# First attention of a two-layer kernel: the value products of a step move to the middle of the step

## The chip, the cores and the metric

One Trainium2 chip, one core. The metric is the device time of one execution in microseconds, the median of three runs. A profiled execution comes on top of these, with its own time.

## The reference

Two adaLN layers on a sequence of 1024 tokens of width 256. The change touches the attention of the first layer alone (32 query heads, 8 key and value heads, head size 8):

```python
q = (X @ Wq).reshape(B, S, N_HEADS, HEAD_DIM).transpose(0, 2, 1, 3)
k = (X @ Wk).reshape(B, S, N_KV_HEADS, HEAD_DIM).transpose(0, 2, 1, 3)
v = (X @ Wv).reshape(B, S, N_KV_HEADS, HEAD_DIM).transpose(0, 2, 1, 3)
k = jnp.repeat(k, num_groups, axis=1)
v = jnp.repeat(v, num_groups, axis=1)
scores = jnp.einsum('bhqd,bhkd->bhqk', q, k) / np.sqrt(HEAD_DIM)
weights = jax.nn.softmax(scores, axis=-1)
out = jnp.einsum('bhqk,bhkd->bhqd', weights, v)
...
h = _layernorm(x, axis=-1) * (1 + ca) + sa
x = x + ga * _L0_attn_ref(h, L0_attn_Wq, L0_attn_Wk, L0_attn_Wv, L0_attn_Wo)
```

A mixture of 16 experts, a four-layer attention and a mixture of 64 experts follow. They are the longer part of the kernel.

## The kernel before

`attention0_heads` (L496) is one block in which TensorE (PE), ScalarE (ACT), VectorE (DVE) and GpSimd (POOL) each have a written program, joined by semaphores. The order of the work on every engine is the order of these programs; no scheduler changes it.

**Units and steps.** The work is 16 units (`UNITS`: 8 key heads, the queries in two halves of 512) of 8 steps (`STEPS`: 128 keys each). A unit computes four query heads. Scores are computed twice, once with queries on the partitions, for the maximum of each row, and once with keys on the partitions, for the exponentials.

**Maxima.** `max_blocks` (L691, matmul at L703) writes one or two blocks of 128 queries by 512 keys to PSUM, `find_max` (L888, reduce at L894) takes their row maxima on VectorE. A filling of one or two blocks is called an entry. Entries alternate between two places, banks 4 and 5 for two blocks and bank 6 for one, and `m_bank` (L630) makes entry n wait until the reduce of entry n-2 is over (`max_free`). The maxima run 42 blocks ahead of the steps, so that those of a unit are complete before it starts; each step takes up four blocks, which is two or three entries. From the last steps of unit 14 on there are none. `split_max` (L899) turns a unit's maxima into two addends for the scores, on VectorE, in step 5 of the unit before.

**Scores and exponentials.** `scores` (L707, matmul at L714) writes two heads (a pair) to a two-bank place, banks 0 and 1 or 2 and 3 in turn, after waiting that the exponential which read it last is done (`score_free`). ScalarE takes one exponential per pair (L869).

**Value products.** `values` (L719, matmul at L728) multiplies the exponentials of one step with the values: four matmuls of fp32, which the trace shows as eight records, each of them on 32 columns of the array. They run two steps late (`LAG`): step k of the program issues `values(u * STEPS + kt - LAG)`. All eight steps of a unit add up in one bank, `PVB`. `values_out` (L801) copies that bank out on ScalarE once the eighth is done (`o_out`), and the first value products of the next unit wait for this copy:

```python
pe.wait_ge(score_free, exps_done(u, kt))
if kt == 0 and u:
    pe.wait_ge(o_out, u)
```

Because of the lag the eighth value products of a unit stand in step 1 of the next, and the first of the next in step 2. On ScalarE the copy stands behind both exponentials of step 1 (L871).

**Extras.** At the start of some steps PE also spreads keys (`keys`, step 1 of some units), spreads a later unit's queries (`spread_q`, L676, step 3), turns the output of the unit before (`turn`, L737, step 4; VectorE reads it in `outputs`, L914), and makes the next unit's queries with their maxima (`spread_q_max`, L684 and L687, step 6). In unit 15 the transposes and products of the attention's output are issued from step 4 on (`ao.turn`, `ao.product`).

**The order within a step** is written out in PE's loop (L760 to L787): extras, first entry of maxima, scores of the first pair, second entry, scores of the second pair, output work in unit 15, value products, third entry if there is one. Matmuls of maxima and scores use 64 rows of the array each, upper or lower (`tile`), and the code chooses which of a pair's two comes first so that neighbours use different rows.

Of the kernel before, what the change touches and what calls it, by code (L numbers as in the profile page):

```python
# [495 lines left out]
def attention0_heads(nc, chip, att, norm, T_BANKS, M_BANKS):  # L496
# [4 lines left out]
    UNITS, STEPS = KV_HEADS * NH, NJ  # L501
# [3 lines left out]
    SLOTS, LAG = 4, 2  # L505
# [6 lines left out]
    with ExitStack() as ctx:  # L512
# [18 lines left out]
        def group_of(u):  # L531
            return u // NH, u % NH

        def head_of(pair, tile):

            return pair + 2 * tile

        def tile_rows(tile):

            return slice(tile * 2 * QUAD, (tile + 1) * 2 * QUAD)  # L540
# [67 lines left out]
        def turn_step(u):  # L608
            return TURN_LAST if u == UNITS - 1 else TURN_STEP

        def maxima_of(u):

            return max(n for x, (n, _) in m_place.items() if isinstance(x, int) and x // BLOCKS == u) + 1

        def exps_done(u, kt):

            return s_place[u, kt, 1][0] + 1

        @block.tensor
        def _(pe):  # L620
            def s_bank(key):

                n, slot, before, job = s_place[key]
                if before:
                    pe.wait_ge(score_free, before)
                if job:
                    pe.wait_ge(job_done, job)
                return SCORE_BANKS[slot]
# [34 lines left out]
            def keys(g):  # L663
                bank = s_bank(("rep", g))
                if g == 0:
                    pe.wait_ge(weights.r_ready, 1)
                    pe.wait_ge(job_done, NH)
                for half in range(NH):
                    last = nc.tensor.matmul(ps[:, bank + half, :], rk_r[:, g, :],
                                            qT[:, 4, half * HALF:(half + 1) * HALF], start=True, stop=True)  # L670
                last.then_inc(score_full, 1)

            def spread_q(u):
                g, qh = group_of(u)
                pe.wait_ge(job_done, NH + (g // 2) * NH + qh + 1)
                nc.tensor.matmul(ps[:, s_bank(("qa", u)), :], repq_r[:, g % 2, :],  # L676
                                 qT[:, g // 2, qh * HALF:(qh + 1) * HALF], start=True, stop=True)\
                    .then_inc(score_full, 1)

            def spread_q_max(u):  # L680
                g, qh = group_of(u)
                bank = s_bank(("qb", u))
                pe.wait_ge(m_ready, u + 1)
                nc.tensor.matmul(ps[:, bank, :], repq_r[:, g % 2, :], qT[:, g // 2, qh * HALF:(qh + 1) * HALF],  # L684
                                 start=True, stop=False)
                for q in range(4):
                    last = nc.tensor.matmul(ps[:, bank, q * P:(q + 1) * P], m4[:, u % 2, q, :], id_r[:],  # L687
                                            start=False, stop=(q == 3))
                last.then_inc(score_full, 1)

            def max_blocks(x):  # L691

                bank = m_bank(x)
                for i in range(m_place[x][1]):
                    u, p = divmod(x + i, BLOCKS)
                    g, qh = group_of(u)
                    j, pair, half, tile = p // BLOCKS_Q, p // (2 * NH) % 2, p // 2 % NH, p % 2
                    h, rows = head_of(pair, tile), tile_rows(tile)
                    if p == 0:
                        pe.wait_ge(score_free, s_place["qa", u][0] + 1)  # L700
                    if qh == 0 and j == 0 and half == 0:
                        pe.wait_ge(att.kk_done, g * GQ + 2 * pair + tile + 1)
                    last = nc.tensor.matmul(ps[:, bank + i, :], qa[rows, u % 2, j * P:(j + 1) * P],  # L703
                                            kk[g % 2][rows, h, half * HALF:(half + 1) * HALF], start=True, stop=True)
                last.then_inc(max_full, 1)

            def scores(u, kt, pair, first):  # L707

                bank = s_bank((u, kt, pair))
                if kt == 0 and pair == 0:  # L710
                    pe.wait_ge(score_free, s_place["qb", u][0] + 1)
                for tile in (first, 1 - first):
                    rows = tile_rows(tile)
                    last = nc.tensor.matmul(ps[:, bank + tile, :],  # L714
                                            kk[group_of(u)[0] % 2][rows, head_of(pair, tile), kt * P:(kt + 1) * P],
                                            qb[rows, u % 2, :], start=True, stop=True)
                last.then_inc(score_full, 1)

            def values(step):  # L719

                if step < 0:
                    return
                u, kt = divmod(step, STEPS)
# [3 lines that stand above are left out]
                for h in range(GQ):  # L727
                    last = nc.tensor.matmul(ps[h * QUAD:(h + 1) * QUAD, PVB, :], vall[:, group_of(u)[0], kt, :],  # L728
                                            probs[:, step % SLOTS, h, :], start=(kt == 0), stop=(kt == STEPS - 1),
                                            skip_group_check=True)  # L730
                last.then_inc(pv_mm, 1)

            def turn(u):
                pe.wait_ge(o_out, u + 1)
                bank = m_bank(("turn", u))
                for q in range(4):
                    last = nc.tensor.transpose(ps[:, bank, q * P:(q + 1) * P], ot[:, u % 2, q * P:(q + 1) * P],  # L737
                                               chip.ident[:])
                last.then_inc(max_full, 1)
# [20 lines left out]
            for u in range(UNITS):  # L760
                for kt in range(STEPS):
                    if kt == turn_step(u) and u:
                        turn(u - 1)
                    if kt == REP_STEP and ("rep", u // NH + 3) in s_place and u % NH == 0 and u // NH + 3 >= KREPS:
                        keys(u // NH + 3)
                    if kt == QA_STEP and u + 2 < UNITS:
                        spread_q(u + 2)
                    if kt == QB_STEP and u + 1 < UNITS:
                        spread_q_max(u + 1)
                    blocks = step_blocks[u, kt]  # L770
                    tile = 1
                    for x in blocks[0:1]:
                        max_blocks(x)
                        tile = (x + m_place[x][1] - 1) % 2
                    scores(u, kt, 0, 1 - tile)
                    for x in blocks[1:2]:
                        max_blocks(x)
                        tile = (x + m_place[x][1] - 1) % 2
                    scores(u, kt, 1, 1 - tile)
                    if u == UNITS - 1 and kt == OUT_TURN:  # L780
                        pe.wait_ge(max_free, m_place["turn", u - 1][0] + 1)
                        ao.turn(pe, 0, T_BANKS)
                    if u == UNITS - 1 and kt >= OUT_PRODUCTS:
                        ao.product(pe, 0, kt - OUT_PRODUCTS, M_BANKS)
                    values(u * STEPS + kt - LAG)
                    for x in blocks[2:]:
                        max_blocks(x)  # L787
            ao.done(pe, 0)
# [6 lines left out]
        def _(act):  # L795
            def keep_q(dst, kind, u):
                n, slot, _, _ = s_place[kind, u]
                act.wait_ge(score_full, n + 1)
                nc.scalar.activation(dst[:, u % 2, :], ps[:, SCORE_BANKS[slot], :], ACT.Copy).then_inc(score_free, 1)
# [7 lines left out]
            def keep_hi(k):  # L807

                n, slot, _, _ = s_place["job", k]
                act.wait_ge(score_full, n + 1)  # L810
                if k >= 2:
                    act.wait_ge(job_done, k - 1)
                nc.scalar.activation(hi[:, k % 2, :], ps[:, SCORE_BANKS[slot], :], ACT.Copy).then_inc(score_free, 1)
# [1604 lines left out]
```

## Time and profile before

| | us |
|---|---|
| median of 3 runs | 1128.55 |
| lowest and highest | 1123.95, 1129.16 |
| the profiled execution's own time | 1129.26 |
| its span, first to last instruction | 1127.5 |
| PE busy over the span | 1056.5 (94%) |
| DVE busy | 796.8 (71%) |
| ACT busy | 606.1 (54%) |
| POOL busy | 214.9 (19%) |

The stage of the change runs from about 75 to 460 us. In the rows PE is a matmul on TensorE, PEld a weight load, DVE is VectorE, ACT ScalarE; L703 is a line of the program; "x3" counts instructions merged into one row, whose second number is then the time from the first one's start to the last one's end. A bracket at the end of a row is idle time of the engine ahead of it and what ended it. Ends of matmuls are modelled.

### The profile page before, as it was taken

The numbers are of one execution on the slowest core, as the hardware profiler recorded it, in microseconds if no ns is written. First come the engines' busy times: TensorE is split into PE (matmuls) and PEld (weight loads), VectorE is DVE, ScalarE is ACT, GpSimd is POOL, SyncE is SP. The second block draws the span as 40 slices with busy tenths as digits, with TensorE's granted clock in tenths as the row PEclk, the third lists the DMA queues.
The fourth block names the chain that finished last, engine by engine and source line by source line (L and its number), as shares of the span: only waits on it lengthen the run. The fifth ranks groups of instructions, "written<-read, shape, count | busy, mean of one in ns | idle before, by whom it ended". The sixth has DMA issues, their size and how long they took to land. (4 is left out here: it accounts for less than half of the span.)

```text
span 1127.5 us, 15447 instructions
## 1 busy us (share of the span) xinstructions
PE 1056.5 (94%) x5504; PEld 701.7 (62%) x5504; DVE 796.8 (71%) x1230; ACT 606.1 (54%) x831; POOL 214.9 (19%) x166
## 2 busy tenths in 40 slices
PE   7889999999999899899999799999999989999997
PEld 6443333333333333587887588888888767788886
DVE  6587888888888882546666775474746766777766
ACT  2336777777777777332222354353534345666664
POOL 4300101101011000233545000000000603544430
PEclk8888999999999999889999999999999999999999
DMA  4000000000000000313233100000000103544442
GB/s 142 1 1 1 1 1 1 1 1 1 1 1 1 1 1 1 113 68 134 101 106 96 42 1 20 1 19 0 0 0 1 56 19 94 160 144 144 140 123 63
DMA packets 27656, 50.73 MB, mean 45 GB/s; under 512 B 7216, under 2 KB 14128, under 8 KB 27600
## 3 DMA queue, kind: packets, MB, share of 16 engines
q1 hardware_dynamic: 27600, 49.99, 14.1%
q8 instruction: 34, 0.56, 0.2%
q14 instruction: 22, 0.18, 0.0%
HBM read 48.61 MB, written 1.38 MB: 44 GB/s over the span
## 5 line engine op out<-in xcount | busy, mean ns | idle before, releaser
L894 DVE TENSOR_REDUCE ac_mxp<-ps 128x2 f32<-128x1024 f32 (+1 forms) x337 | 312.5, 964 | 56.9 <-PE ps L703 55.4
L869 ACT ACTIVATE ac_p<-ps 128x1024 f32<-128x1024 f32 x256 | 249.2, 1022 | 75.5 <-PE ps L714 71.3
L703 PE MATMUL ps<-a_kk,ac_qa 64*128 64x512 f32 x512 | 158.8, 482 | 33.4 <-DVE ac_mxp L894 29.9
L703 PEld LDWEIGHTS ps<-a_kk,ac_qa 64*128 64x128 f32 x512 | 66.8, 187 | 177.6 <-DVE ac_mxp L894 138.6
L728 PE MATMUL ps<-ac_p,a_vall 128*32 128x512 f32 x1024 | 137.8, 611 | 0.1
L714 PE MATMUL ps<-ac_qb,a_kk 64*128 64x512 f32 x512 | 134.0, 428 | 1.9 <-ACT ac_p L869 1.3
L1460 DVE TENSOR_TENSOR e_hl<-e_hf,e_hh 128x512 fp32r<-128x512 f32 x96 | 102.7, 1107 | 44.2 <-ACT e_hh L1618 43.5
L1720 DVE TENSOR_TENSOR e_hf<-e_t,e_cwb 128x512 f32<-128x512 f32 x96 | 86.3, 926 | 9.3 <-POOL e_hl L1460 8.9
L955 POOL CAST a_kk<-a_krep 32x1024 fp32r<-32x1024 f32 x32 | 33.2, 1037 | 306.0 <-ACT ac_p L869 286.3
L714 PEld LDWEIGHTS ps<-ac_qb,a_kk 64*128 64x128 f32 x512 | 64.6, 189 | 18.5 <-ACT ac_p L869 11.1
L1602 ACT ACTIVATE a_out<-ps 128x512 f32<-128x512 f32 x68 | 40.7, 599 | 61.1 <-PE ps L407 59.9
L1602 ACT ACTIVATE e_a<-ps 128x512 f32<-128x512 f32 x34 | 20.3, 598 | 95.9 <-PE ps L407 95.9
L1618 ACT ACTIVATE e_hh<-e_hf 128x512 fp32r<-128x512 f32 x96 | 55.6, 621 | 23.6 <-DVE e_hf L1720 23.0
L1348 POOL MEMSET e_zero<- 128x1 f32 x2 | 0.2, 98 | 335.5 <-PE ps L407 239.5
L2105 ACT ACTIVATE b_pth<-ps 128x1024 fp32r<-128x1024 f32 x32 | 32.9, 1028 | 50.1 <-PE ps L1997 50.1
L1502 PE MATMUL ps<-e_hh,b_qkh 128*128 128x512 f32 x136 | 54.5, 401 | 2.6 <-ACT e_hh L1618 2.6
L1707 DVE TENSOR_TENSOR e_t<-e_a,ps 128x512 f32<-128x512 f32 x34 | 23.4, 688 | 46.7 <-PE ps L407 32.5
L407 PE MATMUL ps<-h_hi,e_wh 128*128 128x512 f32 x136 | 54.1, 398 | 0.7 <-PEq L1034 0.5
L1502 PE MATMUL ps<-e_hh,b_qkl 128*128 128x512 f32 x136 | 54.4, 400 | 0.0
L1336 POOL TENSOR_TENSOR b_qkl<-e_raw,b_qkh 128x512 fp32r<-128x512 f32 x34 | 53.6, 1577 | 2.7
L407 PE MATMUL ps<-h_hi,b_qkh 128*128 128x512 f32 x136 | 53.8, 395 | 0.3 <-PEq L1878 0.3
L407 PE MATMUL ps<-h_lo,e_wh 128*128 128x512 f32 x136 | 53.7, 395 | 0.0
(259 smaller groups left out, 2144.7 us busy)
## 6 DMA issues: line engine op xcount, KB each, us to landing
e_cwb<-e_cwd SPq DMA_DIRECT2D x64, 256.0 KB, 3.8
e_raw<-in_experts SPq DMA_DIRECT2D x34, 256.0 KB, 2.5
e_cwb<-e_cwd SPq DMA_DIRECT2D x16, 512.0 KB
e_raw<-in_experts SPq DMA_DIRECT2D x17, 384.0 KB, 2.9
mo_w<-in_wmod SPq DMA_DIRECT2D x2, 1536.0 KB, 7.7
x_tok<-in_x SPq DMA_DIRECT2D x2, 512.0 KB, 4.2
out_x<-a_out SPq DMA_DIRECT2D x4, 256.0 KB, 2.3
a_out<-in_rep_k SPq DMA_DIRECT2D x1, 512.0 KB, 8.7
```

The lines of the kernel that those rows point to most:

```text
L407: last = nc.tensor.matmul(pe_out, w(k), m(k), start=(opens and i == 0), stop=(closes and i == n - 1))
L703: last = nc.tensor.matmul(ps[:, bank + i, :], qa[rows, u % 2, j * P:(j + 1) * P], kk[g % 2][rows, h, half * HALF:(half + 1) * HALF], start ...
L714: last = nc.tensor.matmul(ps[:, bank + tile, :], kk[group_of(u)[0] % 2][rows, head_of(pair, tile), kt * P:(kt + 1) * P], qb[rows, u % 2, : ...
L728: last = nc.tensor.matmul(ps[h * QUAD:(h + 1) * QUAD, PVB, :], vall[:, group_of(u)[0], kt, :], probs[:, step % SLOTS, h, :], start=(kt == ...
L869: nc.scalar.activation(probs[:, step % SLOTS, pair::2, :], ps[:, bank:bank + 2, :], ACT.Exp, scale=SCALE).then_inc(score_free, 1)
L894: nc.vector.tensor_reduce(flat[:, p:p + size], ps[:, bank:bank + size, :], AX.X, ALU.max)\
L1336: nc.gpsimd.tensor_tensor(w_lo[:], raw[:], w_hi[:].bitcast(F32), ALU.subtract).then_inc(self.w_split, 1)
L1460: op(hl[:, ring, :], source, hh[:, ring, :].bitcast(F32), ALU.subtract).then_inc(hl_done, 1)
L1502: return nc.tensor.matmul(chip.ps[:, c * NH + half, :], w[slot][:, WUP + c * P:WUP + (c + 1) * P], h[:, ring, :], start=opens, stop=closes ...
L1602: nc.scalar.activation(a[:, parity, :], chip.ps[:, bank, :], ACT.Silu if gated else ACT.Relu)\
L1618: nc.scalar.activation(hh[:, ring, :], source, ACT.Copy).then_inc(hh_done, 1)
L1720: nc.vector.tensor_tensor(hf[:, ring, :], t[:, t_slot, half, :], cwb[:, cw_slot, half, :], ALU.mult)\
```

## The change

The call of `values` moves from behind the second pair's scores (and behind the output work of unit 15) to directly behind the first pair's scores, ahead of the second entry of maxima:

```diff
                     scores(u, kt, 0, 1 - tile)
+                    values(u * STEPS + kt - LAG)
                     for x in blocks[1:2]:
                         max_blocks(x)
                         tile = (x + m_place[x][1] - 1) % 2
                     scores(u, kt, 1, 1 - tile)
                     if u == UNITS - 1 and kt == OUT_TURN:
                         pe.wait_ge(max_free, m_place["turn", u - 1][0] + 1)
                         ao.turn(pe, 0, T_BANKS)
                     if u == UNITS - 1 and kt >= OUT_PRODUCTS:
                         ao.product(pe, 0, kt - OUT_PRODUCTS, M_BANKS)
-                    values(u * STEPS + kt - LAG)
                     for x in blocks[2:]:
                         max_blocks(x)
```

PE alone has another order; DVE, ACT, POOL and SP issue the same instructions in the same order. The semaphores waited for and their values stay as they are.

TensorE in steps 1 and 2 of a unit, before, from the last value products of the unit before (first row) to the first of this unit. L703 are maxima, L714 scores, L728 value products; `ac_mfre` is `max_free`, `ac_sfre` is `score_free`, `ac_out` is `o_out`.

```order
L728 MATMUL ps<-ac_p,a_vall 32x512 [waits ac_sfre]
L728 MATMUL ps<-ac_p,a_vall 32x512 x3
L703 MATMUL ps<-a_kk,ac_qa 128x512 [waits ac_mfre]
L714 MATMUL ps<-ac_qb,a_kk 128x512 [waits ac_sfre]
L714 MATMUL ps<-ac_qb,a_kk 128x512
L703 MATMUL ps<-a_kk,ac_qa 128x512 [waits ac_mfre]
L703 MATMUL ps<-a_kk,ac_qa 128x512
L714 MATMUL ps<-ac_qb,a_kk 128x512 [waits ac_sfre]
L714 MATMUL ps<-ac_qb,a_kk 128x512
L728 MATMUL ps<-ac_p,a_vall 32x512 [waits ac_out,ac_sfre]
```

The same place with the change, from the last value products of the unit before to the first of this unit:

```order
L728 MATMUL ps<-ac_p,a_vall 32x512 [waits ac_sfre]
L728 MATMUL ps<-ac_p,a_vall 32x512 x3
L703 MATMUL ps<-a_kk,ac_qa 128x512 [waits ac_mfre]
L703 MATMUL ps<-a_kk,ac_qa 128x512
L714 MATMUL ps<-ac_qb,a_kk 128x512 [waits ac_sfre]
L714 MATMUL ps<-ac_qb,a_kk 128x512
L703 MATMUL ps<-a_kk,ac_qa 128x512 [waits ac_mfre]
L714 MATMUL ps<-ac_qb,a_kk 128x512 [waits ac_sfre]
L714 MATMUL ps<-ac_qb,a_kk 128x512
L728 MATMUL ps<-ac_p,a_vall 32x512 [waits ac_out,ac_sfre]
```

The second entry and the second pair's scores of step 1 stood ahead of these last value products and now follow them; those of step 2 stood ahead of the value products that wait for `ac_out` and now stand behind them.

TensorE in step 6 of a unit, before, from the queries with their maxima (L684, L687; `ac_mrdy` is the split of the maxima) to the value products:

```order
L684 MATMUL ps<-a_qT,a_repq_r 128x512 [waits ac_mrdy,ac_sfre]
L687 MATMUL ps<-a_id_r,ac_m 128x128 x4
L703 MATMUL ps<-a_kk,ac_qa 128x512 [waits ac_mfre]
L714 MATMUL ps<-ac_qb,a_kk 128x512 [waits ac_sfre]
L714 MATMUL ps<-ac_qb,a_kk 128x512
L703 MATMUL ps<-a_kk,ac_qa 128x512 [waits ac_mfre]
L703 MATMUL ps<-a_kk,ac_qa 128x512
L714 MATMUL ps<-ac_qb,a_kk 128x512 [waits ac_sfre]
L714 MATMUL ps<-ac_qb,a_kk 128x512
L728 MATMUL ps<-ac_p,a_vall 32x512 [waits ac_sfre]
```

The same place with the change:

```order
L684 MATMUL ps<-a_qT,a_repq_r 128x512 [waits ac_mrdy,ac_sfre]
L687 MATMUL ps<-a_id_r,ac_m 128x128 x4
L703 MATMUL ps<-a_kk,ac_qa 128x512 [waits ac_mfre]
L714 MATMUL ps<-ac_qb,a_kk 128x512 [waits ac_sfre]
L714 MATMUL ps<-ac_qb,a_kk 128x512
L728 MATMUL ps<-ac_p,a_vall 32x512 [waits ac_sfre]
L728 MATMUL ps<-ac_p,a_vall 32x512 x3
L703 MATMUL ps<-a_kk,ac_qa 128x512 [waits ac_mfre]
L703 MATMUL ps<-a_kk,ac_qa 128x512
L714 MATMUL ps<-ac_qb,a_kk 128x512 [waits ac_sfre]
L714 MATMUL ps<-ac_qb,a_kk 128x512
```

The value products now stand between the first pair's scores and the second entry of maxima.

## Rows read from the trace of the kernel before

**Rows 1.** The page: busy time, share of the span, instructions.
```profile
PE 1056.5 (94%) x5504; PEld 701.7 (62%) x5504; DVE 796.8 (71%) x1230; ACT 606.1 (54%) x831; POOL 214.9 (19%) x166
```

**Rows 2.** Stretches: start and end, length, busy per engine, PEclk, DMA share, GB/s.
```profile
74.00:91.00 17.00, 16.71 (x56) 7.46 (x54) 11.39 (x13) 9.06 (x10) 0.00 (x0) 0.50 0.00 0
...
100.00:410.00 310.00, 287.64 (x1826) 114.75 (x1818) 268.50 (x341) 231.82 (x254) 24.89 (x24) 1.00 0.00 1
```

**Rows 3.** Waits from 100 to 450 us: who for whom, us in total, times, longest.
```profile
PEld ps L703 <- DVE ac_mxp L894: 118.6, 143, 1.3
...
DVE ac_mxp L894 <- PE ps L703: 40.4, 111, 0.7
```

**Rows 4.** Groups by shape, 100 to 450 us: busy us, mean ns, idle before.
```profile
L894 DVE TENSOR_REDUCE ac_mxp<-ps 128x2 f32<-128x1024 f32 x153 | 186.9, 1222 | 20.7 <-PE ps L703 19.2
...
L894 DVE TENSOR_REDUCE ac_mxp<-ps 128x1 f32<-128x512 f32 x138 | 94.6, 686 | 21.2 <-PE ps L703 21.2
```

**Rows 5.** Order of time, unit 13, steps 0 to 3: start us, us, instruction.
```profile
389.71 3.04 DVE L894 TENSOR_REDUCE ac_mxp<-ps 128x2 f32<-128x1024 f32 x3 [0.52 <-PE ps L703]
...
390.99 0.50 PE L703 MATMUL ps<-a_kk,ac_qa 64*128 64x512 f32 x2 [0.86 <-DVE ac_mxp L894]
...
391.33 0.40 PE L714 MATMUL ps<-ac_qb,a_kk 64*128 64x512 f32 x2
...
391.65 1.07 PE L728 MATMUL ps<-ac_p,a_vall 128*32 128x512 f32 x8
391.77 1.02 ACT L869 ACTIVATE ac_p<-ps 128x1024 f32<-128x1024 f32 x1 [0.52 <-PE ps L714]
...
392.65 0.49 PE L703 MATMUL ps<-a_kk,ac_qa 64*128 64x512 f32 x1
...
392.79 0.60 ACT L805 ACTIVATE ac_ot<-ps 128x512 f32<-128x512 f32 x1
...
393.18 1.83 DVE L894 TENSOR_REDUCE ac_mxp<-ps 128x1 f32<-128x512 f32 x2 [0.42 <-PE ps L703]
...
393.76 1.06 PE L728 MATMUL ps<-ac_p,a_vall 128*32 128x512 f32 x8
...
395.29 0.69 DVE L894 TENSOR_REDUCE ac_mxp<-ps 128x1 f32<-128x512 f32 x1 [0.28 <-PE ps L703]
```

**Rows 6.** Order of time on ScalarE alone, 410 to 420 us.
```profile
416.28 0.60 ACT L805 ACTIVATE ac_ot<-ps 128x512 f32<-128x512 f32 x1
```

**Rows 7.** Order of time, unit 13, steps 3 to 7.
```profile
396.15 1.82 DVE L894 TENSOR_REDUCE ac_mxp<-ps 128x2 f32<-128x1024 f32 x2 [0.17 <-PE ps L703]
...
398.33 1.23 DVE L894 TENSOR_REDUCE ac_mxp<-ps 128x2 f32<-128x1024 f32 x1 [0.35 <-PE ps L703]
...
399.61 0.50 PE L703 MATMUL ps<-a_kk,ac_qa 64*128 64x512 f32 x2 [0.73 <-DVE ac_mxp L894]
...
400.15 1.82 DVE L894 TENSOR_REDUCE ac_mxp<-ps 128x2 f32<-128x1024 f32 x2
...
402.28 1.23 DVE L894 TENSOR_REDUCE ac_mxp<-ps 128x2 f32<-128x1024 f32 x1 [0.31 <-PE ps L703]
...
404.09 3.63 DVE L894 TENSOR_REDUCE ac_mxp<-ps 128x1 f32<-128x512 f32 x4
...
405.11 0.50 PE L703 MATMUL ps<-a_kk,ac_qa 64*128 64x512 f32 x1
...
405.96 0.50 PE L703 MATMUL ps<-a_kk,ac_qa 64*128 64x512 f32 x2
...
408.15 1.82 DVE L894 TENSOR_REDUCE ac_mxp<-ps 128x1 f32<-128x512 f32 x2 [0.43 <-PE ps L703]
```

**Rows 8.** Order of time, unit 15, which has no maxima.
```profile
430.70 0.91 PE L714 MATMUL ps<-ac_qb,a_kk 64*128 64x512 f32 x4
...
431.30 3.77 ACT L869 ACTIVATE ac_p<-ps 128x1024 f32<-128x1024 f32 x4 [0.24 <-PE ps L714]
```

**Rows 9.** Order of time, unit 0, at the lower clock.
```profile
84.01 1.94 PE L728 MATMUL ps<-ac_p,a_vall 128*32 128x512 f32 x8
```

## The prediction

> **What bounds the kernel now.** I read the page first, then the stretches, the waits, and last the order of time. Over the whole span TensorE is busy for 94% and VectorE for 71% [rows 1], but the change touches one stage only, the first attention, and in it the shares are others: from 100 to 410 us PE shows 288 of 310 us, VectorE 268, ScalarE 232, and TensorE's clock is granted in full [rows 2]. PE's busy time says little, since it counts matmuls from weight load to modelled end. The list of waits names the pair that paces the stage: PE's weight loads of the maxima wait 118.6 us for VectorE's reduces, and the reduces wait 40.4 us for the maxima [rows 3]. Each waits for the other, over two buffers.
>
> So I look at the loop. Reduces of two banks take 1.22 us, of one bank 0.69 [rows 4], and one of each in a row 1.82, so they overlap by 0.08 [rows 5]. Entry n may be filled once the reduce of entry n-2 is over. In time order (unit 13, steps 0 to 3) [rows 5]: value products begin at 391.65 and the next maxima at 392.65, so they hold PE for 1.00; maxima to reduce is 0.53 (392.65 to 393.18); maxima, scores, then products is 0.66 (390.99 to 391.65); maxima to the scores behind them is 0.34 (390.99 to 391.33). VectorE's only sizeable waits stand at the first entry behind value products: 0.52 at 389.71, 0.42 at 393.18, 0.28 at 395.29. The other reduces run nearly back to back, and this repeats in every unit, 23.5 us each (the next unit's copy of the head group's output stands at 416.28, this one's at 392.79) [rows 5, 6].
>
> **The change, part by part.** No instruction is added or dropped, and DVE, ACT, POOL and SP keep their order. On PE the four value products (eight records) move up, past entry b and the second pair's scores. I call a step's entries a, b, c, and the products of step k V(k).
>
> *One wait for another.* A just-in-time entry is issued when a reduce ends. If V follows its scores, the next entry's data are there after 0.05 + 0.66 + 1.00 + 0.53 = 2.24; VectorE has 1.22 + 0.69 - 0.16 = 1.75 to do and could start the next 0.08 before its end, so it waits 2.24 - 1.67 = 0.57. Before, b is that entry and what waits is c or the next a; after, a is that entry and b waits. The sum of sizes is the same, so the price is too: near 0.6 in steps 0 and 1, near 0.38 in steps 2 and 7 (PE is the slower one there), before and after. All V's of these four steps together: +0.04.
>
> *Step 3:* before 0.43 (0.35 at 398.33 and the overlap of 0.08) and 0.25 (0.17 at 396.15) at the a behind V(2), c and the query spread [rows 7]; after, 0.60. That is -0.08.
> *Step 4:* before 0.39 behind V (0.31 at 402.28); after, V follows a, issued at 399.61: 399.61 + 0.66 + 1.00 + 0.53 = 401.80 against a reduce begun at 400.15, which frees VectorE at 401.29 [rows 7]. That is 0.51: +0.12.
> *Step 5:* V hides under the splitting of the maxima, which lies between the reduce at 402.28 and the four in a row from 404.09 [rows 7], before and after: 0.
> *Step 6* costs most of this kind. After the query-with-maxima products a is issued at 405.11. Before, b follows when its buffer is free (405.96) and its reduce, the last of four in a row from 404.09, starts without a wait at 406.50; V stands behind [rows 7]. Now V begins at 405.78, b at 406.78, its reduce at 407.31, with VectorE free from 406.42: 0.89 to 0.92. In exchange the waits at 406.50 (0.08) and 408.15 (0.43 + 0.08) go: +0.34.
> The eight steps: 0.04 - 0.08 + 0.12 + 0.34 = **+0.42 per unit**. For units 0 to 13: +5.9.
>
> *A new wait.* The four value products of step 2 open the accumulation of a new head group in the one bank that ScalarE still has to copy out (`o_out`), and that copy stands on ScalarE's queue behind both exponentials of step 1. Before, V(2) has time: copy 392.79 to 393.39, V(2) at 393.76, with no wait in its row [rows 5]. The change pulls at both ends. From the start of a in step 1 (its buffer freed) I add: V(1) at 0.66, b at 1.66, second scores at 2.00, their exponential 0.44 later (391.33 to 391.77) at 2.44, end 3.46, copy end 4.06, V(2) allowed at 4.11. PE would be there sooner. V(2) follows its step's a by 1.11 where b and the second scores stand between (392.65 to 393.76) and a just-in-time entry by 0.66 without them, so two matmuls side by side take 0.23: a with half of the first scores of step 2 at 2.23, the other half at 2.46, V(2) at 2.79. PE stands still for **1.32**. Behind V(2) in PE's queue are b and the second scores of step 2, then c. VectorE has done a; b's bank is long free, so nothing takes the wait up: b's reduce starts 1.32 later, and a of step 3 is issued when that reduce ends. ScalarE waits for the second scores too. I take the same for the four units that spread keys in step 1. 14 units (1 to 14): 14 x 1.32 = +18.5. In unit 15, which has no maxima, the scores of step 2 wait for the first exponential of step 1, which ends 0.1 after the second begins: scores at 0.15 from there, V(2) at 0.49, allowed at 1.62 (1.02 + 0.60): +1.1.
>
> *The last unit otherwise.* It has no maxima, and ScalarE and PE set its pace together: four exponentials take 3.77 us, 1.89 for two, with a short wait ahead of every second pair, behind V (0.24; scores at 430.70, exponential at 431.30) [rows 8]. With V between the pairs one V stands in each step's loop as before. At the very end the change takes waits of ScalarE away (output products then stand behind scores, not ahead of V) and bares a residual of 0.8 us that V hid: I take 0, and an estimate of 2 us as bound either way. The first unit has V from step 2, at the lower clock for two steps: 0.35 instead of 0.42, kept in the 5.9.
>
> Sum: 5.9 + 18.5 + 1.1 = +25.5. The profiled execution took 1129.26, so 1154.8. The median of the three runs is 0.7 lower, so I forecast **1154.0** (+2.3%).
>
> *A price that the trace does not show* is what the clock does when PE stands still for 1.3 us once per unit. The rows say: nothing, the clock was granted in full for the 310 us with PE idle for over 22 of them [rows 2], and I take 0. The other end: at the lower clock (granted 0.50, 1.2 GHz) the eight records of V took 1.94 instead of 1.07 [rows 5, 9], 0.8 more of each us. If one PE-bound step of 2.11 (V at 391.65 to V at 393.76) ran so in each unit, that would be 2.11 x 0.8 = 1.7 per unit.
> The Trainium skill speaks against this change here: its page "TensorE: Matmul & The Clock Gate" (A second HAM failure mode: psum-queue depth-cycling) holds that frequent short idle times between groups of matmuls make the clock swing between its two levels. By that rule the sum would be the one of the last rival below; in the trace PE idles briefly in every unit and the clock stays.
>
> **Rivals.** All have the same change of order, which the listing shows.
> 1. *The copy does not bind.* The data of V(2)'s bank come free in time, for instance since ScalarE is early where I have it late. For: before, 0.32 were to spare. Against: from the second scores of step 1 to V(2) it was 2.43 (391.33 to 393.76) and is 0.79, which takes 1.64. It gives 1128.55 + 5.9 = 1134.5, which is no change by measurement.
> 2. *The wait is partly taken up*, half of it, because VectorE or PE catch up behind it: 1128.55 + 5.9 + 9.8 = 1144. Against: all entries behind it are issued just in time, so nothing is stored up.
> 3. *Faster.* V no longer stands ahead of entry c. If b's data came before VectorE is through with a, c's waits would simply go: 0.60, 0.36, 0.43 and 0.37 in steps 0, 2, 3 and 7, 1.76 x 14 = 25 us. That gives 1104, or 1123 with the new wait of 19.6. It decides at the 1.67 that VectorE still has to work against 2.24 that PE needs: V and what stands with it would have to be 0.57 shorter. For: c is indeed issued behind scores alone. Against: b takes c's place.
> 4. *The clock falls* in each unit as priced above: 15 x 1.7 = 25 on top, 1179.
>
> **How the numbers follow.** My case 0.80, with its own range 1147 to 1161 (0.1 either way per wait of each unit is about 1.5 per kind, the end of the stage 2, and the spread of the runs is 5). Rival 1: 0.08, rival 2: 0.05, rival 3: 0.04, rival 4: 0.03. The range 1140 to 1162 holds nearly all of my case and rival 2, and leaves out rivals 1, 3 and 4, 0.15, and the rim of mine. A measurement of this kernel can tell about 0.5%, 5.6 us, from no change. Faster by more: rival 3, 0.04. Within: rival 1, 0.08. Slower: the rest, 0.88.
>
> **What would show it.** In the profile after: value products that waited for `ac_ot` of ScalarE, 15 of them, 1.0 to 1.3 each; units 1 to 13 of 25.2 us instead of 23.5; VectorE's wait at b of step 2 near 1.7 us, at b of step 6 near 0.9 less the overlap, none at c; reduces' waits for maxima up from 40 to 60 to 65 us in the stretch; granted clock full; everything from the end of this stage on as before but 25 us later. The prediction is wrong if value products do not wait for the copy, if c still waits where b does as well, or if the added time stands behind the stage.

## The result, and the profile after

| | before | after |
|---|---|---|
| median of 4 runs, same chip (us) | 1128.86 | 1150.21 |
| lowest and highest | 1123.95, 1131.48 | 1147.57, 1152.48 |
| the profiled execution: time, span | 1129.26, 1127.5 | 1152.48, 1150.7 |

The ratio is 1.0193, with an interval of 1.0168 to 1.0218, clear of 1: the change makes the kernel 21.4 us slower. The forecast was 1154.0.

The page of after, first its busy line, then the groups of the maxima's reduce and of the value products (busy, mean ns, idle time ahead of them and what ended it):

```profile
PE 1052.1 (91%) x5504; PEld 706.7 (61%) x5504; DVE 797.0 (69%) x1230; ACT 610.0 (53%) x831; POOL 214.4 (19%) x166
...
L894 DVE TENSOR_REDUCE ac_mxp<-ps 128x2 f32<-128x1024 f32 (+1 forms) x337 | 311.1, 963 | 77.5 <-PE ps L703 76.0
...
...
L728 PE MATMUL ps<-ac_p,a_vall 128*32 128x512 f32 x1024 | 137.0, 607 | 18.3 <-ACT ac_ot L805 18.3
```

The busy times of the engines are those of before [rows 1] within 5 us: the same work, further apart. The last line is new. Value products now show 18.3 us of idle time ahead of them, all of it ended by ScalarE's copy of the output. The stretches of after, to be read against [rows 2]:

```profile
74.00:91.00 17.00, 14.68 (x51) 7.08 (x49) 13.52 (x16) 6.76 (x8) 0.00 (x0) 0.70 0.00 0
100.00:410.00 310.00, 264.56 (x1708) 108.56 (x1712) 250.56 (x320) 219.73 (x237) 24.83 (x24) 1.00 0.00 1
```

In 310 us of the stage VectorE does 320 operations and not 341, at an unchanged granted clock of 1.00: 6% fewer, as the units are 6.8% longer. The list of waits of after from 100 to 450 us (who for whom, us, times, longest), against [rows 3]:

```profile
PEld ps L703 <- DVE ac_mxp L894: 93.4, 111, 1.3
DVE ac_mxp L894 <- PE ps L703: 63.7, 97, 1.6
...
PE ps L728 <- ACT ac_ot L805: 17.3, 14, 1.2
```

The balance between the two has shifted: the maxima wait for the reduces less (118.6 to 93.4) and the reduces wait for the maxima more (40.4 to 63.7). VectorE does the same work as before, so what it waits more is what a unit takes longer; the table further down shows it entry by entry. Now in order of time, after, unit 13, steps 1 and 2 (start us, us, instruction, idle time ahead), which answers to [rows 5]:

```profile
412.01 1.81 DVE L894 TENSOR_REDUCE ac_mxp<-ps 128x2 f32<-128x1024 f32 x2
...
412.15 0.50 PE L703 MATMUL ps<-a_kk,ac_qa 64*128 64x512 f32 x1 [0.33 <-DVE ac_mxp L894]
...
412.81 1.06 PE L728 MATMUL ps<-ac_p,a_vall 128*32 128x512 f32 x8
...
413.81 0.50 PE L703 MATMUL ps<-a_kk,ac_qa 64*128 64x512 f32 x2
...
414.15 0.40 PE L714 MATMUL ps<-ac_qb,a_kk 64*128 64x512 f32 x2
...
414.35 1.82 DVE L894 TENSOR_REDUCE ac_mxp<-ps 128x2 f32<-128x1024 f32 x2 [0.52 <-PE ps L703]
...
414.58 1.02 ACT L869 ACTIVATE ac_p<-ps 128x1024 f32<-128x1024 f32 x1 [0.57 <-PE ps L714]
415.50 0.59 ACT L805 ACTIVATE ac_ot<-ps 128x512 f32<-128x512 f32 x1
...
416.24 1.06 PE L728 MATMUL ps<-ac_p,a_vall 128*32 128x512 f32 x8 [1.24 <-ACT ac_ot L805]
...
417.23 0.50 PE L703 MATMUL ps<-a_kk,ac_qa 64*128 64x512 f32 x2
...
417.77 3.05 DVE L894 TENSOR_REDUCE ac_mxp<-ps 128x2 f32<-128x1024 f32 x3 [1.60 <-PE ps L703]
```

a, b and c are the entries of a step and V(k) the value products of step k, as in the prediction. From a of step 1 (412.15) it is 0.66 to V(1), 1.66 to b, 2.00 to the second scores, 2.43 to their exponential, 3.94 to the end of the copy (it starts 0.10 before the exponential ends), and 4.09 to V(2), ahead of which PE stood idle for 1.24. Behind V(2), b and then its reduce are late: 1.60 in the bracket, and with the overlap of 0.08 that reduces in a row have, 1.68. Step 6 of the same unit, which answers to the second half of [rows 7]:

```profile
427.71 2.41 DVE L894 TENSOR_REDUCE ac_mxp<-ps 128x1 f32<-128x512 f32 x3
...
428.73 0.50 PE L703 MATMUL ps<-a_kk,ac_qa 64*128 64x512 f32 x1
...
429.39 1.07 PE L728 MATMUL ps<-ac_p,a_vall 128*32 128x512 f32 x8
...
430.39 0.50 PE L703 MATMUL ps<-a_kk,ac_qa 64*128 64x512 f32 x2
...
430.93 1.82 DVE L894 TENSOR_REDUCE ac_mxp<-ps 128x2 f32<-128x1024 f32 x2 [0.81 <-PE ps L703]
...
433.04 3.04 DVE L894 TENSOR_REDUCE ac_mxp<-ps 128x2 f32<-128x1024 f32 x3 [0.29 <-PE ps L703]
```

b of step 6 waits 0.89 with the overlap, b of step 7 0.37, and no c has a wait of its own.

**Where the time came from.** VectorE's waits in unit 13, bracket plus overlap, entry by entry:

| step | 0 | 1 | 2 | 3 | 4 | 5 | 6 | 7 | sum |
|---|---|---|---|---|---|---|---|---|---|
| before | c 0.60 | b 0.08 | a 0.50, c 0.36 | a 0.25, c 0.44 | a 0.18 | a 0.39 | b 0.08 | a 0.51, c 0.37 | 3.76 |
| after | a 0.08, b 0.50 | b 0.60 | b 1.68 | a 0.08, b 0.50 | a 0.19, b 0.50 | none | b 0.89 | b 0.37 | 5.39 |

The unit takes 23.50 us before and 25.10 after (copy to copy), so unit less waits is 19.74 and 19.71: the work of VectorE, unchanged. From the first copy to the fifteenth, 14 units, the spans show 327.9 and 349.7: +21.8. Unit 15 adds 0.6. The rest of the two spans' difference of 23.2 isn't of the change: the part ahead of the stage's first reduce +5.1 (it is 39 to 44 us long in the profiles of this study, with no relation to the order that was tried), the first unit -1.5 (less of it at the lower clock, 0.70 and not 0.50 granted from 74 to 91 us), everything behind the stage -2.8.

### The profile page after: what moved, and what is told of

Its sections match the earlier page's. It is cut to its first block and busy times, and to the rows that moved or that the text cites. A ratio compares the mean times of both kernels' runs of the same rounds, so it can differ in the third digit from the quotient of the medians.

```text
span 1150.7 us, 15447 instructions
## 1 busy us (share of the span) xinstructions
PE 1052.1 (91%) x5504; PEld 706.7 (61%) x5504; DVE 797.0 (69%) x1230; ACT 610.0 (53%) x831; POOL 214.4 (19%) x166
## 3 DMA queue, kind: packets, MB, share of 16 engines
HBM read 48.61 MB, written 1.38 MB: 43 GB/s over the span
## 5 line engine op out<-in xcount | busy, mean ns | idle before, releaser
L869 ACT ACTIVATE ac_p<-ps 128x1024 f32<-128x1024 f32 x256 | 257.9, 1024 | 109.2 <-PE ps L714 107.5
L703 PE MATMUL ps<-a_kk,ac_qa 64*128 64x512 f32 x512 | 161.4, 469 | 36.5 <-DVE ac_mxp L894 22.6
L703 PEld LDWEIGHTS ps<-a_kk,ac_qa 64*128 64x128 f32 x512 | 70.8, 187 | 168.2 <-DVE ac_mxp L894 110.9
L728 PE MATMUL ps<-ac_p,a_vall 128*32 128x512 f32 x1024 | 137.0, 607 | 18.3 <-ACT ac_ot L805 18.3
L714 PE MATMUL ps<-ac_qb,a_kk 64*128 64x512 f32 x512 | 134.7, 422 | 0.6 <-ACT ac_p L869 0.6
L714 PEld LDWEIGHTS ps<-ac_qb,a_kk 64*128 64x128 f32 x512 | 65.2, 187 | 14.3 <-ACT ac_p L869 8.5
L1602 ACT ACTIVATE e_a<-ps 128x512 f32<-128x512 f32 x34 | 20.3, 597 | 93.4 <-PE ps L407 93.4
L728 PEld LDWEIGHTS ps<-ac_p,a_vall 128*32 128x32 f32 x1024 | 20.7, 108 | 64.1 <-issue 30.5
```

Of the source, the lines that this page charges most:

```text
L714: last = nc.tensor.matmul(ps[:, bank + tile, :], kk[group_of(u)[0] % 2][rows, head_of(pair, tile), kt * P:(kt + 1) * P], qb[rows, u % 2, : ...
L869: nc.scalar.activation(probs[:, step % SLOTS, pair::2, :], ps[:, bank:bank + 2, :], ACT.Exp, scale=SCALE).then_inc(score_free, 1)
L1602: nc.scalar.activation(a[:, parity, :], chip.ps[:, bank, :], ACT.Silu if gated else ACT.Relu)\
```

## The experiments

Each is timed beside the kernel before on the same chip (its medians there: 1129.14 to 1129.75). All times are in us. "Unit" is the distance of two copies in units without a spread of keys, "waits" the sum of VectorE's waits in unit 13 as above; the last column is PE's idle time ahead of one V(2) that the copy ended.

| kernel | median (runs) | ratio and interval | unit | waits | unit less waits | V(2) for the copy |
|---|---|---|---|---|---|---|
| before | | 1 | 23.50 | 3.76 | 19.74 | 0 |
| after | 1150.21 (4) | 1.0193 [1.0168, 1.0218] | 25.10 | 5.39 | 19.71 | 1.24 |
| e1_copy_early | 1132.91 (10) | 1.0031 [1.0018, 1.0045] | 23.79 | 4.07 | 19.72 | 0 |
| e2_step2_back | 1137.27 (4) | 1.0075 [1.0052, 1.0099] | 24.20 | 4.49 | 19.71 | 0 |
| e3_step6_back | 1158.66 (4) | 1.0254 [1.0225, 1.0283] | 25.50 | 5.78 | 19.72 | 1.24 |
| e4_copy_late_in_before | 1153.43 (4) | 1.0211 [1.0186, 1.0235] | 24.88 | 5.16 | 19.72 | 1.29 |
| e5_only_step1 | 1129.86 (10) | 1.0003 [0.9991, 1.0016] | 23.28 | 3.55 | 19.73 | 0 |
| e6_only_step2 | 1140.83 (4) | 1.0098 [1.0072, 1.0124] | 24.30 | 4.61 | 19.69 | 0.15 |
| e7_steps67_back_copy_early | 1122.49 (6) | 0.9941 [0.9923, 0.9959] | 23.12 | 3.41 | 19.71 | 0 |
| e8_v_between_entries | 1126.91 (10) | 0.9997 [0.9974, 1.0020] | 23.22 | 3.49 | 19.73 | 0 |
| e9_best | 1117.37 (6) | 0.9898 [0.9875, 0.9921] | 22.65 | 2.98 | 19.67 | 0 |
| e10_copy_early_in_before | 1145.77 (4) | 1.0142 [1.0110, 1.0174] | 24.53 | 4.82 | 19.71 | 0 |
| e11_only_step0 | 1122.99 (12) | 0.9939 [0.9922, 0.9955] | 23.12 | 3.42 | 19.70 | 0 |

The column "unit less waits" is near 19.7 us in all thirteen. That is bookkeeping rather than a discovery: VectorE does the same work in every order, so a unit is this work plus VectorE's waits, and the same could be written down for any other engine. What it gives is a way to place each change of the time: an order is judged by VectorE's waits, each at its entry and with what ended it. That PE's own work isn't the limit is seen from e9, whose unit takes 22.65 with the same matmuls. Where an edit adds lines, the reduce, the copy and the exponential stand a few lines further down than in before (L897 or L904, L808 or L815, L872).

### The new wait

**e1_copy_early** is the change with ScalarE's copy ahead of the second exponential of step 1:

```diff
                     for pair in range(2):
+                        if kt == LAG - 1 and u and pair == 0:
+                            values_out(u - 1)
...
-                    if kt == LAG - 1 and u:
-                        values_out(u - 1)
```

(the call stands behind the first pair's exponential.)

> The change as it is, and ScalarE's copy of the value products' bank moved from behind both exponentials of step 1 to between them. My theory: the wait of the value products of step 2 for this copy (PE L728 <- ACT L805, 18.3 us in 15 waits) goes to zero, VectorE's wait at entry b of step 2 falls from 1.68 to 0.38 us, a unit takes 23.8 us instead of 25.1, and the kernel 1131 to 1135. Rival, it is V ahead of b that costs and the copy only happens to end last: another wait takes its place, the unit stays near 25 us and the kernel near 1150.

It came out as expected, 17.3 us faster than the change (17.9 if each is taken against the kernel before that was timed beside it). Unit 13, steps 1 and 2:

```profile
393.83 1.07 PE L728 MATMUL ps<-ac_p,a_vall 128*32 128x512 f32 x8
...
394.96 0.60 ACT L805 ACTIVATE ac_ot<-ps 128x512 f32<-128x512 f32 x1
...
395.94 1.07 PE L728 MATMUL ps<-ac_p,a_vall 128*32 128x512 f32 x8
...
396.93 0.50 PE L703 MATMUL ps<-a_kk,ac_qa 64*128 64x512 f32 x2
...
397.47 1.82 DVE L894 TENSOR_REDUCE ac_mxp<-ps 128x2 f32<-128x1024 f32 x2 [0.29 <-PE ps L703]
```

The copy starts 1.13 after V(1) begins and is over at 395.56, before V(2) wants the bank. Only b of step 2 differs from after (0.37, not 1.68), and the unit is 1.31 shorter. So the wait for the copy costs 1.31 per unit, and what is left of the change, +0.29, is the moved value products themselves.

**e4_copy_late_in_before** makes the wait without the change: before, with the copy one exponential later (behind the first of step 2).

```diff
-                    if kt == LAG - 1 and u:
-                        values_out(u - 1)
...
+                        if kt == LAG and u and pair == 0:
+                            values_out(u - 1)
```

> The kernel before, with its order on PE, and ScalarE's copy put one exponential later (behind the first one of step 2). My theory: the mechanism of the change without the change. The copy ends some 1.6 us later, the value products of step 2 wait about 1.3 us for it (15 times), and c behind them comes as much later: 1129 + 18 = 1145 to 1148. Rival, in the order of before entries a and b in VectorE's hands take the wait up: under 1133.

Unit 13, V(2) and c of step 2:

```profile
392.47 1.07 PE L728 MATMUL ps<-ac_p,a_vall 128*32 128x512 f32 x8 [1.29 <-ACT ac_ot L805]
...
394.00 0.69 DVE L894 TENSOR_REDUCE ac_mxp<-ps 128x1 f32<-128x512 f32 x1 [1.65 <-PE ps L703]
```

V(2) waits in all 15 units, c of step 2 rises from 0.36 to 1.73, and the undisturbed unit is 1.38 longer: the mechanism is confirmed in the old order too. The time is above what was expected; in the profiled execution 5.7 us of it go with two falls of the clock, which the last section tells of.

**e10_copy_early_in_before** puts e1's copy into before.

> The kernel before with ScalarE's copy between the two exponentials of step 1 and nothing else. Theory: the early place only suits value products that stand in the middle of step 1. Here they end later (392.65 in the trace of before), the copy holds the second exponential back by about 1.4 us, the second scores of step 2 wait for its banks, and V(2) and c come up to 0.8 later: 1134 to 1141. Rival, the early copy helps by itself, and is what made the version with steps 6 and 7 put back faster than before: 1123 to 1128.

Worse than expected. Its order of time:

```profile
405.66 1.06 PE L728 MATMUL ps<-ac_p,a_vall 128*32 128x512 f32 x8
...
406.79 0.60 ACT L805 ACTIVATE ac_ot<-ps 128x512 f32<-128x512 f32 x1 [1.55 <-PE ps L728]
...
407.29 2.85 ACT L869 ACTIVATE ac_p<-ps 128x1024 f32<-128x1024 f32 x3
...
408.36 0.50 PE L714 MATMUL ps<-ac_qb,a_kk 64*128 64x512 f32 x2 [0.75 <-ACT ac_p L869]
...
410.31 0.69 DVE L894 TENSOR_REDUCE ac_mxp<-ps 128x1 f32<-128x512 f32 x1 [1.30 <-PE ps L703]
```

V(1) stands at the end of step 1 there, so the early copy makes ScalarE wait 1.55 for it; the second exponential is held up behind the copy, and the second scores of step 2 then wait 0.75 for their banks. V(2) follows them, and c of step 2 behind it waits 1.38 (with the overlap), where it was 0.36 before; that is nearly all of the 1.03 by which the unit is longer. The copy's old place fits the old order, its early place the new one: the change moved one end of this hand-over and not the other.

### The two ends of the wait

**e5_only_step1** moves V(1) alone, **e6_only_step2** V(2) alone, and **e2_step2_back** everything but V(2). In before:

```diff
                     scores(u, kt, 0, 1 - tile)
+                    if kt == LAG - 1:
+                        values(u * STEPS + kt - LAG)
...
-                    values(u * STEPS + kt - LAG)
+                    if not (kt == LAG - 1):
+                        values(u * STEPS + kt - LAG)
```

(e6 has `kt == LAG` in both places, e2 `kt != LAG`.)

> Only step 1 has the change; in all other steps the value products stay behind the second scores. Theory: the copy gets late through step 1 (second scores and their exponential stand behind V(1)), so value products of step 2 wait some 0.86 us for it, but b and the second scores of step 2 are ahead of that wait, and VectorE loses little: about 0.2 per unit, 1132 to 1134. Rival, the pull at this end is enough for the whole price: 1145 or more.

> Only step 2 has the change. Theory: V(2) comes sooner but the copy is early as before, so the wait for it is 0 to 0.15 us; what costs is that V(1) at the end of step 1 and V(2) in the middle of step 2 have only one entry between them (as V(6) and V(7) had in the run with step 6 put back), about 0.5 per unit, 1135 to 1138. Rival, V(2) ahead of b is the cause of the wait for the copy by itself: 1145 or more, with value products waiting over 1 us for it.

> The change in every step but step 2, where the value products stand behind the second pair's scores again. My theory: the copy is still late (it depends on step 1), value products still wait for it, some 0.86 instead of 1.2 us, but b and the second scores are now ahead of the wait, so VectorE works through it: its waits of step 2 fall from 1.68 to about 0.55, some 0.9 of a unit is given back, 1150 - 13 = 1137. Rival, only the length of the wait counts and not what stands behind it: 0.3 to 0.4 per unit back, 1145.

In e5 (V(1) moved alone) and in e2 (all moved but V(2)) the expected 0.86 of wait did not come, but for 0.1 in unit 15. e2 shows why:

```profile
402.37 0.59 ACT L808 ACTIVATE ac_ot<-ps 128x512 f32<-128x512 f32 x1
...
402.50 0.51 PE L703 MATMUL ps<-a_kk,ac_qa 64*128 64x512 f32 x2 [0.64 <-DVE ac_mxp L897]
...
403.17 1.07 PE L728 MATMUL ps<-ac_p,a_vall 128*32 128x512 f32 x8
```

Once V(1) stands in the middle, b of step 2 has to wait for its buffer (0.64), which pushes V(2) behind it to 403.17, and the copy is over at 402.96. I had counted with a later copy and not with this wait at b, which holds V(2) back as well. The wait of 1.24 needs both moves. e5 was forecast at 1132 to 1134 and is as fast as before: its undisturbed unit is 0.22 shorter, but units that spread keys are 0.2 longer (24.12). For the total of e2 the expectation held all the same, but by another sum: no copy wait, and b and c of step 2 with a of step 3 wait 0.84 together, 0.39 more than in e1. e6 waits for the copy as little as expected (0.15 in most units, 0.25 in four, 0.85 in unit 15), and is yet slower than expected, 0.80 per unit and not 0.5: V(1) at the end of step 1 and V(2) in the middle of step 2 have one entry between them, and VectorE waits 0.51 at a and 1.28 at b.

### The small terms, and what a value product costs

**e3_step6_back** (guard `kt != QB_STEP`, step 6) should have given back the largest small term.

> The change in every step but step 6, where the value products go back behind the second pair's scores. My theory prices step 6 at +0.3 per unit (0.89 at b against 0.08 and 0.50 at b and the next a): 1150 - 4.5 = 1145 to 1146, with the waits 0.08 in step 6 and 0.50 at a of step 7 as before. Rival, all moved value products cost the same small sum: 1149 to 1150.

It is 8 us slower than the change instead, 0.40 in each of 14 units and 0.9 in unit 15 by the trace, and the rest within the spread of the runs. Steps 6 and 7:

```profile
410.16 1.06 PE L728 MATMUL ps<-ac_p,a_vall 128*32 128x512 f32 x8
...
411.69 0.69 DVE L897 TENSOR_REDUCE ac_mxp<-ps 128x1 f32<-128x512 f32 x1 [0.42 <-PE ps L703]
...
411.82 1.06 PE L728 MATMUL ps<-ac_p,a_vall 128*32 128x512 f32 x8
...
413.35 1.82 DVE L897 TENSOR_REDUCE ac_mxp<-ps 128x2 f32<-128x1024 f32 x2 [0.97 <-PE ps L703]
```

The two value products begin 1.66 apart, with one single-block entry between them. Step 6 gives back 0.81, as expected, but a and b of step 7 now wait 0.51 and 1.04 where they waited 0 and 0.37. The idea that each value product has a price of its own falls here. In its place the rows give a rule. From the begin of a value product it takes 1.53 until the data of the entry behind it are there (1.00, and 0.53 from maxima to reduce); the wait is what of these 1.53 isn't covered by the reduces still to do when it begins. Here V(7) begins at 411.82, VectorE is through at 411.69 + 0.69 = 412.38, which covers 0.56 and leaves 0.97: the bracket.

The same sum for after: V(1) begins at 412.81 and two reduces end at 412.01 + 1.81 = 413.82, covered 1.01, left 0.52, which is the bracket at 414.35. V(6) begins at 429.39 and three reduces end at 427.71 + 2.41 = 430.12, covered 0.73, left 0.80; the bracket says 0.81. In unit 13 of the traces of before, after, e3, e6, e8, e9 and e11 the rule meets the wait behind every value product but V(5) within 0.02; V(5) falls into the splitting of the maxima.

**e11_only_step0** tests that from the other side: before, with V(0) alone in the middle (guard `kt == 0`, as in e5). V(7) then still stands ahead of c of step 7, and V(0) behind a of step 0.

> The kernel before with the change in step 0 alone. Theory: what counts is how many entries lie between two value products. V(7) at the end of step 7 and V(0) in the middle of step 0 have two (c, a), issued one behind the other without a wait, so V(0) costs VectorE 0.22 at b instead of 0.60 at c, and V(1) sits four entries on: 0.38 x 14 = 5.3 less, 1123 to 1125. Rival, the gain of the other version came from its other places or from the early copy: 1129.

It came out as expected, and with this one line moved in one step the kernel is 0.6% faster than before (interval 0.5 to 0.8%). From V(7) to V(0):

```profile
380.69 1.07 PE L728 MATMUL ps<-ac_p,a_vall 128*32 128x512 f32 x8
...
381.69 0.80 PE L703 MATMUL ps<-a_kk,ac_qa 64*128 64x512 f32 x3
...
382.22 3.79 DVE L897 TENSOR_REDUCE ac_mxp<-ps 128x1 f32<-128x512 f32 x4 [0.29 <-PE ps L703]
...
382.65 1.06 PE L728 MATMUL ps<-ac_p,a_vall 128*32 128x512 f32 x8
```

V(7) has left both buffers empty, so c (one block) and a (two) are issued in a row from 381.69 on. When V(0) begins at 382.65, reduces are there until 382.22 + 0.69 + 1.22 - 0.08 = 384.05: covered 1.40, left 0.13. With the overlap that is 0.21; the trace has 0.22 at b, where c of step 0 waited 0.60. The unit is 0.38 shorter.

**e7_steps67_back_copy_early** is e1 with steps 6 and 7 as before (guard `kt < QB_STEP`), so that V(7) and V(0) stand as in e11.

> The change with the early copy, and steps 6 and 7 both put back, so that V(6) and V(7) keep two or three entries between them. Theory: the remaining +0.3 per unit of the change is step 6, and it goes: waits 0.08 at b of step 6, 0.50 and 0.37 in step 7 and 0.08 and 0.50 in step 0, unit 23.5 us, 1128 to 1130. Rival, the mixture of places costs at each seam whatever stands there: 1133 or more.

Better than expected. The waits of steps 6 and 7 are those of before, as I had it; I had left b of step 0 at 0.58, and it fell to 0.22. That was seen here first, and e11 was made to test it alone.

**e8_v_between_entries** takes e1 and puts the first pair's scores ahead of a in every step, so that value products stand directly between a and b:

```diff
-                    tile = 1
+                    tile = (blocks[0] + 1) % 2 if blocks else 1
+                    scores(u, kt, 0, 1 - tile)
                     for x in blocks[0:1]:
                         max_blocks(x)
...
-                    scores(u, kt, 0, 1 - tile)
                     values(u * STEPS + kt - LAG)
```

> A version of its own: copy early, and each step is scores of the first pair, a, V, b, scores of the second pair, c. Theory: what VectorE waits is the time from a just-in-time entry to the next entry; without the scores between a and V it is 0.33 shorter (0.34 + 1.00 + 0.53 + 0.05 = 1.92 against 1.67, a wait of 0.25 in place of 0.57), in steps 0, 1, 3, 4 and 6, while steps 2 and 7 are set by PE: 5 x 0.33 x 14 = 23 us less, 1110 to 1116. Rival, PE's total work is the bound and the waits only move to another entry: 1130.

Where b paid, it pays less, as expected: 0.27 and 0.28 in steps 0, 3 and 4, 0.36 in step 1. But scores ahead of a delay a where a is issued just in time: a of step 3 waits 0.34 (0.08 in e1), b of step 6 still 0.82, and units that spread keys take 24.01. The unit is 0.57 shorter than e1's where 1.65 was expected, and the kernel is no faster than before.

**e9_best** takes from each what paid: e7, and e8's order in steps 1 and 4 alone, in units where step 1 spreads no keys.

```diff
-                    tile = 1
+                    spread = kt == REP_STEP and ("rep", u // NH + 3) in s_place and u % NH == 0 and u // NH + 3 >= KREPS
+                    between = kt in (1, 4) and bool(blocks) and not spread
+                    if between:
+                        tile = (blocks[0] + 1) % 2
+                        scores(u, kt, 0, 1 - tile)
+                    else:
+                        tile = 1
...
-                    scores(u, kt, 0, 1 - tile)
+                    if not between:
+                        scores(u, kt, 0, 1 - tile)
+                    if kt < QB_STEP:
+                        values(u * STEPS + kt - LAG)
...
```

> The version with steps 6 and 7 put back and the early copy (1122.5), and in steps 1 (where no keys are spread) and 4 the first scores ahead of a, so that V stands directly between a and b. Theory: the waits at b of these steps fall from 0.60 to 0.36 and from 0.50 to 0.27, as they did in the run with this order in every step, and nothing else moves: 0.47 x 14 = 6.6 less, 1115 to 1118. Rival, as in that run the waits come back at other entries: 1122 or more.

It came out as expected: 12 us (1.0%) faster than before, 33 faster than the change. Its step 1, and V(2):

```profile
377.38 3.77 DVE L904 TENSOR_REDUCE ac_mxp<-ps 128x2 f32<-128x1024 f32 x4
...
379.47 0.49 PE L703 MATMUL ps<-a_kk,ac_qa 64*128 64x512 f32 x1
...
379.90 1.06 PE L728 MATMUL ps<-ac_p,a_vall 128*32 128x512 f32 x8
...
381.03 0.60 ACT L815 ACTIVATE ac_ot<-ps 128x512 f32<-128x512 f32 x1
...
381.44 1.82 DVE L904 TENSOR_REDUCE ac_mxp<-ps 128x2 f32<-128x1024 f32 x2 [0.29 <-PE ps L703]
...
382.02 1.06 PE L728 MATMUL ps<-ac_p,a_vall 128*32 128x512 f32 x8
```

V(1) follows a by 0.43 where it was 0.66. It begins at 379.90 with reduces until 381.15: covered 1.25, left 0.28, and b's wait is 0.37 with the overlap in place of 0.60. The copy is over at 381.63, before V(2).

## Why the prediction was right, and where it was off

**What paces the stage: right.** The reduces and the maxima wait for each other, and every change of the unit's time stands in VectorE's waits for maxima, at the entries behind the value products.

**The new wait (18.5 of the 25.5): right.** 1.32 per unit was forecast; taking it away gives 1.31 (e1), making it alone in the old order gives 1.38 (e4). Of the chain of times every step up to the exponential stood within 0.01. The copy begins 0.10 earlier than I had it and V(2) begins 0.15 after the copy's end where I took 0.05; the two errors cancel. Unit 15 waited 1.00 as against 1.1 and shows +0.6. That nothing takes up the wait (rival 2) held: b of step 2 waits 1.68. Rival 1 fell with it. The reason given for the wait, that the change pulls at both ends, held as well, though my sum for one end alone (0.86, in the expectations for e2 and e5) did not: it left out b's own wait for its buffer, and V(2) waits for nothing there.

**The +0.42 per unit for the moved value products: the right sign, mis-sized.** e1 shows +0.29. By the table of waits: the V's of steps 0, 1, 2 and 7 together 0.00 (forecast +0.04), step 3 -0.11 (-0.08), step 4 +0.12 (+0.12, the wait of 0.39 at a of step 5 goes and 0.50 at b comes), step 5 nothing, step 6 +0.30 (+0.34). The common cause is that a just-in-time b waits 0.58 and not 0.60, its own 0.50 and the 0.08 ahead of it, and b of step 6 0.89, not 0.92. Over 14 units this is 1.8 of the miss.

**The sum of the 14 units:** 14 x 1.74 = 24.4 was forecast, 21.8 measured. Of the 0.8 that is left, 0.5 stands in the last of them, taken like the others though its last steps have no maxima: its copy and the next stand 20.86 apart before and 21.91 after, +1.05. The rest of the kernel was forecast as unchanged. In this pair of profiles it differs by +5.1 ahead and -2.8 behind; the medians are 21.4 apart, the stage from its first copy on 22.4 (21.8 and 0.6).

**"The sum of sizes is the same, so the price is too": right for the four steps that it was said of (0.00 against +0.04), wrong as a rule.** For value products moved one by one it fails: e3 and e7 were forecast with a price for each value product, and both missed, by 13 and 6 us; e6, forecast from the single entry between two of them, missed the size. The price is 1.53 less the reduces still to do: 0.97 in e3, 0.52 in the changed kernel's step 1, 0.28 in e9, 0.13 in e11.

**Rival 3, faster:** not this change, but its condition was the right one to look at. It asked for 0.57 less between V and the reduces that cover it. e9 gets 0.23 of that in step 1 by taking two scores' matmuls out from between, and e11 0.38 in step 0, where two entries are issued ahead.

**Rival 4, the clock:** the granted clock was 1.00 throughout 100 to 410 us after, with PE at a stand for 1.24 us once per unit. So the price of 0 that the sum took for it held. The Trainium skill, on its page "TensorE: Matmul & The Clock Gate" (A second HAM failure mode: psum-queue depth-cycling), tells of a kernel in which frequent short pauses between groups of matmuls made the clock swing between its two levels. The trace of the changed kernel doesn't show that from 100 to 410 us; of the thirteen profiles only e4's has a lower clock there.

## What to carry to other kernels

Where two engines hand work back and forth over two buffers, take the one whose work is the same in every order and which waits least, and sum its waits entry by entry. A long piece of other work on its partner costs its own length and the delay to the next data, less what the waiting engine still has to do when the piece begins (here 1.53 less the reduces to do). So place it where most is left to do, and keep two such pieces apart.

When a consumer is moved earlier in its queue, look up every buffer that it reuses and the place of its release in the other engine's queue: here a copy moved by one exponential gave back 17 us of the 21 lost, and the same move made the unchanged order 16 us slower.

## What the hardware showed that I had not expected

**The clock fell in e4 and not in after.** PE's waits ahead of V(2) are nearly the same, 1.24 in units 1 to 14 of after, 1.29 in most units of e4. The stretches of e4 (last three figures: granted clock, DMA share, GB/s):

```profile
100.00:160.00 60.00, 53.20 (x338) 21.00 (x340) 49.24 (x61) 42.57 (x47) 4.13 (x4) 1.00 0.00 1
160.00:230.00 70.00, 62.32 (x357) 24.95 (x354) 52.42 (x69) 45.05 (x51) 4.14 (x4) 0.90 0.00 1
230.00:410.00 180.00, 158.52 (x1004) 63.15 (x1004) 147.57 (x188) 126.91 (x140) 16.55 (x16) 1.00 0.00 1
```

and PE around the first fall:

```profile
161.97 1.07 PE L728 MATMUL ps<-ac_p,a_vall 128*32 128x512 f32 x8 [1.29 <-ACT ac_ot L805]
...
165.66 1.93 PE L728 MATMUL ps<-ac_p,a_vall 128*32 128x512 f32 x8
...
170.50 1.07 PE L728 MATMUL ps<-ac_p,a_vall 128*32 128x512 f32 x8
```

Eight records of value products take 1.93 and not 1.07: the clock is at 1.2 GHz from 164.0 for 3.4 us, and again from 215.2 for 10.2 us, behind a wait of 1.59. The two distances between copies in which it falls are 26.69 and 29.04 instead of 25.18 (the first and the seventh, which spread keys like them), and the one between them is 0.30 longer: 5.7 us in all. Behind other waits of 1.29, and behind one of 1.57, the clock did not fall. So a fall followed two of these stands and not the others; that the stands cause it isn't shown. The end that the prediction gave for it (1.7 per unit, in every unit, 25 us) would have been too high even here. Why two units of e4 and none after is open; no run separates it.
